# Keys' sums of squares as two split matmuls, with keys ahead of values in the steps

**Trace summary.** How to read it: one execution, slowest core, us unless ns; L and a number is a source line. 1 busy time by engine, 2 the same in 40 slices (tenths; PEclk the granted TensorE clock), 3 DMA queues, 4 the chain that set the end, 5 groups by cost and what they waited for, 6 DMA issues and landing times.

```text
span 768.4 us, 12409 instructions
## 1 busy us (share of the span) xinstructions
PE 747.4 (97%) x4631; PEld 628.8 (82%) x4631; DVE 496.2 (65%) x788; ACT 381.8 (50%) x960; POOL 497.1 (65%) x408
## 2 busy tenths in 40 slices
PE   5999999999999999999999999999999999999998
PEld 4879887777778766778889898898898898898986
DVE  3678666768777789758736646548348357366463
ACT  4633677778787789556233424334134233334220
POOL 2764358788888767619397956947857668659500
PEclk9999999999999999999999999999999999999999
DMA  9821011011010111170012122031111111111102
GB/s 284 303 75 42 1 42 42 2 42 43 2 43 1 57 56 56 39 220 4 1 55 59 52 88 77 1 110 56 52 59 55 55 55 56 55 60 50 55 1 96
DMA packets 21531, 48.09 MB, mean 63 GB/s; under 512 B 2032, under 2 KB 3568, under 8 KB 20960
## 3 DMA queue, kind: packets, MB, share of 16 engines
q1 hardware_dynamic: 21472, 47.31, 18.4%
HBM read 43.61 MB, written 1.84 MB: 59 GB/s over the span
## 4 chain that ended last, share of the span: by engine, by line
PE 80%; DVE 10%; ACT 3%; SPq 2%; issue 2%; DMA 2%; DVEq 0%; ACTq 0%
PE ps L307 24%; PE ps L309 22%; PE ps L308 22%; PE ps L629 4%; PE ps L612 3%; PE ps L645 2%; DVE tmp L1590 2%; DMA wv_raw<-in_wvT 2%; DVE blk L1595 2%; ACT prob L981 1%; SPq L362 1%; DVE h_lo L1223 1%; DVE u L1590 1%; SPq L361 1%; DVE nmax L1407 0%
## 5 line engine op out<-in xcount | busy, mean ns | idle before, releaser
L1813 POOL TENSOR_TENSOR prob<-prob,prec 112x1028 f32<-112x1028 f32 x64 | 91.4, 1450 | 33.3 <-DVE prec L1412 32.5
L1915 POOL TENSOR_TENSOR w_res<-w_raw,w_hi 128x512 fp32r<-128x512 f32 x56 | 90.7, 1631 | 32.1 <-ACT w_hi L842 31.5
L981 ACT ACTIVATE prob<-ps,nmax 112x257 f32<-112x257 f32 (+1 forms) x256 | 103.3, 431 | 14.7 <-DVE nmax L1407 14.4
L307 PE MATMUL ps<-ed_hi,h_hi 128*128 128x512 f32 x224 | 88.0, 393 | 1.1 <-DVE h_lo L1223 0.9
L1606 DVE SCALAR_TENSOR_TENSOR acc<-ps,wtok,acc 128x512 f32<-128x512 f32 x56 | 41.7, 748 | 72.8 <-PE ps L309 72.7
L308 PE MATMUL ps<-ed_lo,h_hi 128*128 128x512 f32 x224 | 87.2, 390 | 0.0
L309 PE MATMUL ps<-ed_hi,h_lo 128*128 128x512 f32 x224 | 87.2, 389 | 0.0
L308 PE MATMUL ps<-t_lo,w_hi 128*128 128x448 f32 x224 | 82.0, 366 | 0.0
L307 PE MATMUL ps<-t_hi,w_hi 128*128 128x448 f32 x224 | 81.9, 365 | 0.0
L1824 POOL TENSOR_TENSOR ed_lo<-ed_raw,ed_hi 128x512 fp32r<-128x512 f32 x32 | 40.8, 1306 | 53.4 <-ACT ed_hi L842 53.4
L1173 ACT ACTIVATE blk<-blk 128x896 f32<-128x896 f32 x28 | 26.7, 954 | 90.7 <-DVE blk L1590 90.7
(11 more groups left out here) (286 smaller groups left out, 2044.8 us busy)
## 6 DMA issues: line engine op xcount, KB each, us to landing
ed_raw<-in_wd SPq DMA_DIRECT2D x8, 1024.0 KB, 5.4
w_raw<-in_wg SPq DMA_DIRECT2D x7, 1024.0 KB, 5.5
w_raw<-in_wu SPq DMA_DIRECT2D x7, 1024.0 KB, 5.5
ctx_raw<-in_ctxT SPq DMA_DIRECT2D x8, 768.0 KB, 4.6
txt_raw<-in_ctx_txt SPq DMA_DIRECT2D x2, 944.0 KB, 6.8
X<-in_x SPq DMA_DIRECT2D x1, 1792.0 KB, 14.6
out<-acc SPq DMA_DIRECT2D x7, 256.0 KB, 2.0
wk_raw<-in_wkT SPq DMA_DIRECT2D x2, 512.0 KB, 5.4
```

What stands on the lines that cost most here:

```text
L307: pe.matmul(o, wh, xh, start=first, stop=False)
L981: act.activation(prob[g][:, r, k0:k1], ps[0:S, r, k0:k1], ACT.Exp, bias=nmax[:, g, r, kind:kind + 1], accum_out=psums[:, g, r, kind:kind + ...
L1813: pool.tensor_tensor(p, p, prec[:, g, :, kind:kind + 1].to_broadcast([S, R, k1 - k0]), ALU.mult)\
L1915: pool.tensor_tensor(results[u][i], sources[u][i], f(w_hi[u][i][:]), ALU.subtract).then_inc(w_lo_done[u], 1)
```

**Old kernel.**

- median of 3 runs: 770.7 us
- profiled execution, its time and its span: 770.44 us, 768.4 us
- granted clock of TensorE, whole span: 1.00
- busy over the span: PE, DVE, ACT, POOL: 97%, 65%, 50%, 65%
- 130 to 295 us: PE, DVE, ACT, POOL busy of 165.00 us: 161.94, 130.02, 133.52, 128.10 us
- ones times ksum, 16 records for 8 fp32 matmuls: 5.0 us, mean 392 ns
- ones times KXS, 16 records for 8 fp32 matmuls: 3.0 us, mean 269 ns
- starts of 512-column fp32r matmuls in a row (PE, about 53 us): 52.60, 52.84, 53.07, 53.30 us
- 40 to 290 us: POOL ksq waiting for ACT KR: 24.6 us in 15 waits

**Reference program.**

```python
def rms_norm(x, w, eps=EPS):
    return x * jax.lax.rsqrt(jnp.mean(x * x, axis=-1, keepdims=True) + eps) * w
...
q = rms_norm(linear(x, q_w, q_b), norm_q_w)
k = rms_norm(linear(ctx_txt, k_w, k_b), norm_k_w)
v = linear(ctx_txt, v_w, v_b)
k_img = rms_norm(linear(ctx_img, k_img_w, k_img_b), norm_k_img_w)
v_img = linear(ctx_img, v_img_w, v_img_b)
out = attention(q, k_img, v_img) + attention(q, k, v)
```

**Patch.** Each batch's square sums are rounded to fp32r by ScalarE (ks_hi, text part and image part apart), GpSimd subtracts that from the sums (ks_lo), and TensorE multiplies the ones with ks_hi and ks_lo, 376 columns each, instead of two fp32 matmuls of 258 and 118 columns. ks_lo and ks_hi lie where kx and kr0 lie, so they wait until the refinement of the batch before has read these. In the steps of the middle batches k2 and k3 come ahead of v0 and v1; in the last batch's steps s moves from behind v0 to ahead of v2. The first batch's s moves behind v2 and the last values.

```diff
-UNITS += [(u, 0) for u in ("k0", "k1", "k2", "k3", "v0", "v1", "s", "v2")] + [("vl",)]
+UNITS += [(u, 0) for u in ("k0", "k1", "k2", "k3", "v0", "v1", "v2")] + [("vl",), ("s", 0)]
...
-STEPS = [((u, b), (v, b)) for b in range(2, B - 1) for u, v in (("k0", "k1"), ("v0", "k2"), ("v1", "k3"), ("v2", "s"))]
-STEPS += [((u, B - 1), (v, B - 1)) for u, v in (("k0", "k1"), ("k2", "k3"), ("v0", "s"), ("v1", "v2"))]
+STEPS = [((u, b), (v, b)) for b in range(2, B - 1) for u, v in (("k0", "k1"), ("k2", "v0"), ("k3", "v1"), ("v2", "s"))]
+STEPS += [((u, B - 1), (v, B - 1)) for u, v in (("k0", "k1"), ("k2", "k3"), ("v0", "v1"), ("s", "v2"))]
...
             def square_sums(b):
                 o = begin(("s", b))
-                pe.wait_ge(k_sum, b + 1)
-                pe.wait_ge(txt_sum, 1 + max(0, b - TB + 1))
-                pe.matmul(ps[:, o, 0:IMGP], ones[:, :], ksum[:, :], start=True, stop=True)
-                pe.matmul(ps[:, o, IMGP:KEYS], ones[:, :], KXS[:, b, :], start=True, stop=True).then_inc(fill_mm, 1)
+                pe.wait_ge(ks_lo_done, 2 * b + 2)
+                pe.matmul(ps[:, o, 0:KEYS], ones[:, :], ks_hi[:, :], start=True, stop=False)
+                pe.matmul(ps[:, o, 0:KEYS], ones[:, :], ks_lo[:, :], start=False, stop=True).then_inc(fill_mm, 1)
...
+            def text_sums_split(b):
+                act.wait_ge(txt_sum, 1 + max(0, b - TB + 1))
+                if b:
+                    act.wait_ge(k_refined, b)
+                hi(ks_hi[:, IMGP:KEYS], KXS[:, b, :]).then_inc(ks_hi_done, 1)
+
+            def image_sums_split(b):
+                act.wait_ge(k_sum, b + 1)
+                hi(ks_hi[:, 0:IMGP], ksum[:]).then_inc(ks_hi_done, 1)
...
                 turned(n, 0)
                 turned(n, 1)
+                if g == 2 and b < B - 2:
+                    text_sums_split(b + 2)
+                if g == 3 and b < B - 3:
+                    image_sums_split(b + 2)
...
+            def text_sums_rest(b):
+                if b:
+                    pool.wait_ge(k_refined, b)
+                pool.wait_ge(ks_hi_done, 2 * b + 1)
+                pool.tensor_tensor(ks_lo[:, IMGP:KEYS], KXS[:, b, :], f(ks_hi[:, IMGP:KEYS]), ALU.subtract).then_inc(ks_lo_done, 1)
+
+            def image_sums_rest(b):
+                pool.wait_ge(ks_hi_done, 2 * b + 2)
+                pool.tensor_tensor(ks_lo[:, 0:IMGP], ksum[:], f(ks_hi[:, 0:IMGP]), ALU.subtract).then_inc(ks_lo_done, 1)
...
+                if g == 2 and b < B - 2:
+                    text_sums_rest(b + 2)
+                if g == 3 and b < B - 3:
+                    image_sums_rest(b + 2)
                 if n + 1 < N:
                     normalise(n + 1)
```

More of the change, by code:

```diff
@@ L122, in decoder @@
         ident = at("ident", 0, [P, P])
-        ones = at("ones", 512, [P, P])
+        ones = at("ones", 512, [P, P], F32R)
         col = at("col", 1024, [P, NCOLS])
@@ L146, in decoder @@
         kx, kr0, ka = (at(n, A1 + 20992 + 1504 * i, [P, KEYS]) for i, n in enumerate(("kx", "kr0", "ka")))
+        ks_lo, ks_hi = (at(n, A1 + 20992 + 1504 * i, [P, KEYS], F32R) for i, n in enumerate(("ks_lo", "ks_hi")))
         A2 = A1 + 25504
@@ L278, in decoder @@
             sem(n) for n in ("o4_hi_done", "o4_lo_done", "broadcast_mm", "x1_done", "ln1_var", "ln1_root"))
-        k_sum, k_root_done, k_fin = (sem(n) for n in ("k_sum", "k_root_done", "k_fin"))
+        k_sum, ks_hi_done, ks_lo_done, k_root_done, k_refined, k_fin = (
+            sem(n) for n in ("k_sum", "ks_hi_done", "ks_lo_done", "k_root_done", "k_refined", "k_fin"))
         wq_hi_done, wq_lo_done, xn1_done, xt1_hi_done, xt1_lo_done, t1_mm, q_sum, q_root_done, q_fin = (
@@ L554, in _ @@
             values(0, 1)
-            square_sums(0)
             values(0, 2)
             last_values()
+            square_sums(0)
             def transpose_x1(b):
@@ L584, in query_sums @@
                 pe.wait_ge(q_sum, h + 1)
-                pe.matmul(ps[:, o, 0:HALF], ones[:, :], qsum[h][:, :], start=True, stop=True).then_inc(fill_mm, 1)
+                pe.matmul(ps[:, o, 0:HALF], f(ones[:, :]), qsum[h][:, :], start=True, stop=True).then_inc(fill_mm, 1)
             keys(1, 0)
@@ L952, in _ @@
                 hi(wq_hi[i][:], wq_raw[i][:]).then_inc(wq_hi_done, 1)
+            text_sums_split(0)
+            image_sums_split(0)
             values_out(0, 2)
@@ L965, in _ @@
             keys_out(1, 3)
-            for c in range(C):
+            queries_out(0, 0)
+            text_sums_split(1)
+            image_sums_split(1)
+            for c in range(1, C):
                 queries_out(0, c)
@@ L1076, in attend @@
                 dense_out(STEPS[n][1])
+                if b == B - 3 and g == 2:
+                    image_sums_split(B - 1)
                 if g == 1 and b + 3 < B:
@@ L1281, in key_refine @@
                     dve.wait_ge(k_fin, 8 * b)
-                refine(ka[:], kr0[:], ka[:], kx[:]).then_inc(dve_own, 1)
-                dve.wait_ge(dve_own, own.next())
+                refine(ka[:], kr0[:], ka[:], kx[:]).then_inc(k_refined, 1)
+                dve.wait_ge(k_refined, b + 1)
             def key_norm(b, c):
@@ L1311, in q_norm @@
                 dve.scalar_tensor_tensor(qf, qf, qscale[:, c:c + 1], qa[h], ALU.mult, ALU.mult).then_inc(q_fin, 1)
-            dve.memset(ones[:], 1.0).then_inc(const_ones, 1)
+            dve.memset(f(ones[:]), 1.0).then_inc(const_ones, 1)
             def wk_rest(j):
@@ L1370, in _ @@
             ctx_rest(1)
-            key_mean(0)
             ln1_sums(1)
@@ L1375, in _ @@
                 lo(wq_lo[i][:], wq_raw[i][:], wq_hi[i][:]).then_inc(wq_lo_done, 1)
+            key_mean(0)
             xt1_rest(0)
@@ L1488, in attend @@
                     maxima(n + 2)
+                if STEPS[n][0] and STEPS[n][0][0] == "s":
+                    key_mean(STEPS[n][0][1])
                 if n == QSTEP:
@@ L1799, in _ @@
             pool.tensor_tensor(wv_lo[:], wv_raw[:], f(wv_hi[:]), ALU.subtract).then_inc(wv_lo_done, 1)
-            for b in range(2):
-                for c in range(C):
-                    key_squares(b, c)
             for c in range(C):
+                key_squares(0, c)
+            text_sums_rest(0)
+            image_sums_rest(0)
+            for c in range(C):
+                key_squares(1, c)
+            query_squares(0, 0)
+            text_sums_rest(1)
+            image_sums_rest(1)
+            for c in range(1, C):
                 query_squares(0, c)
@@ L1840, in attend @@
                     o_rest(0)
+                if g == 2 and b < B - 2:
+                    text_sums_rest(b + 2)
+                if g == 3 and b < B - 3:
+                    image_sums_rest(b + 2)
                 if n + 1 < N:
                     normalise(n + 1)
+                if g == 2 and b == B - 3:
+                    image_sums_rest(b + 2)
                 if b == B - 3 and g == 1:
```

**Estimate beforehand.** TensorE was taken to bound the kernel where the change acts. From 770.7 us, shorter sums gain 2.0 us and GpSimd's added work loses 0.3 us: 769.0 us predicted, range 766.3 to 772.3.

**Outcome.** New time over old: 1.0073, so slower.

The changed kernel takes 776.28 us (median of 4 runs, 775.86 to 777.29) against 770.9 us for the kernel before in the same comparison: a ratio of 1.0073, 95% interval 1.0061 to 1.0085. It is 5.4 us slower, outside the range that was forecast and on the other side.

What follows compares the result with a forecast made beforehand.

Steps and rivals of the forecast that it cites:

- GpSimd's loss: On GpSimd, ahead of the next step's normalisation: added subtraction, mostly offset by keys read earlier, taken as 0.3 us loss.
- TensorE's own order bounds this stretch: Between 130 and 295 us TensorE is busy 161.94 of 165.00 us, so only what lies in its order counts.
- The size of the new sum: On TensorE: two split matmuls of 376 columns take about 0.34 us, against 0.65 us for the first fp32 sum.
- the five middle sums gain next to nothing: In the five middle batches a shorter sum only waits longer for VectorE's copy: about 0.1 us each, 0.5 us in all.
- The last batch's sum: Moved ahead of the third transpose with a long unit behind it, it should give about 0.6 us.
- The 1.0 us forecast for the first two sums: In the first two batches the shorter sums on TensorE should give about 0.6 and 0.4 us.
- GpSimd had only 0.05 us to spare in one step: One GpSimd normalisation ends at 199.92 us and the transposes that need it start at 199.97, so GpSimd is tight.
- Its 0.74 us for the subtraction: A 258-wide subtraction on GpSimd costs about what its 0.74 us addition does.
- keys read earlier would give most of this back: GpSimd waited for keys in many steps, so reading them earlier returns most of its added cost, leaving 0.3 us loss.
- The strongest way to slower: Subtractions waiting for ScalarE push normalisation past the transposes by 0.5 to 1 us in five or six batches: 773 us.
- the chance given to a slower kernel: For the whole kernel: slower 0.24, against faster 0.48 and within 0.2% 0.28.

**Why the prediction was wrong.**

The forecast was 769.0 us, faster by 1.7; measured were 776.28 us, slower by 5.4. The main cause: in the fourth attention step of each of the first five batches GpSimd now has to wait for ScalarE's rounding and form the remainder of the image sums before it may normalise the next step's probabilities, and TensorE's transposes wait for these. With that remainder alone left out of five batches the kernel took 772.25 us, the first 21 steps of the attention took 148.14 instead of 151.55 us (147.34 before the change), and TensorE's waits for the probabilities fell from 4.9 to 0.4 us. The step of the forecast that failed is the one that put GpSimd's loss at 0.3 us.

Point by point:

- That TensorE's own order bounds this stretch was right. It was busy 161.94 of 165.00 us in the kernel before (130 to 295 us), so little of a wait put into its order is absorbed.
- The size of the new sum was right: 0.34 us estimated, and the two matmuls start 0.17 us apart. In the first batch the unit went from 0.65 to 0.34 us; the fp32 pair of 258 and 118 columns had held TensorE 3.8 times as long as one fp32r matmul over the 376 columns does (0.17 us). The Trainium skill, "FP8 and Floating Point Precision", section TensorE Precision Notes, has true fp32 as 4 passes through the array. The trace agrees, with 3.8.
- That the five middle sums gain next to nothing was right. The product behind them waits for VectorE's copy of the third transpose, and the saved time shows as five waits of 0.4 us for that copy, 2.0 us in all.
- The last batch's sum, moved ahead of the transpose, was forecast to give 0.6 us; the two steps around it took 0.8 us less. Most of that is the move and not the shorter sum: with the new order and the fp32 sums these steps took 0.5 us less. The steps after it gave 0.6 us back, most of it in one wait for ScalarE's copies that grew from 0.16 to 0.76 us.
- The 1.0 us forecast for the first two sums did not arrive. The first saved time at once, but its place is now close before the keys of batch 1, which need its PSUM bank, and VectorE reads it only behind two long subtractions: 0.76 us of wait for that reading and 0.34 us for the other bank. The new place makes the first of these waits, as it also stood there, with 0.7 us, when the sums went in as fp32. The second sum's saving went into a wait of 0.67 us for the queries' squares. GpSimd finished these at 82.55 us before and at 83.80 after, since the two new remainders (1.80 and 2.22 us) stand among them. The attention began 0.7 us later than before. What failed in this part is that only TensorE's time was counted, and not who must empty the bank.
- The term that decided it was the loss on GpSimd, taken as 0.3 us: with the rounding, the first 21 steps take 5.4 us more than with the new order alone (151.55 against 146.11 us). The forecast saw that GpSimd had only 0.05 us to spare in one step. But that is the second step of its batch, to which the change adds no remainder; in the fourth steps, where it adds the image sums', GpSimd had 0.4 to 1.4 us to spare. Its 0.74 us for the subtraction was right (0.75 measured in one of them). What the sum left out is the wait ahead of it, 0.53 us there, and the like in the step before: the remainder of the text sums waits for ScalarE, which rounds only behind its copies of that step's transposes, and GpSimd stood there for 10.2 us in five waits. It is a chain: squares, then ScalarE, then the remainder, then the normalisation. How much of its cost is the waiting and how much the added work, no run separates.
- That keys read earlier would give most of this back was too much. The new order alone took 770.26 us, with the first 21 steps shortened by 1.2 us to 146.11, and GpSimd early by 2.2 us where it had been early by 0.7. With the order of before and the rounding kept, the kernel took 780.75 us and these steps 154.96, 7.6 us more than before. So the new order took off 3.4 of the 7.6 us, less than half. Of the 5.4 us that the rounding adds to the new order, leaving out the image sums' remainder took back 3.4; of the other 2.0 us, 0.4 is a wait behind the text sums' remainder and 0.7 a wait for VectorE's reading of the sums, and the rest is not traced.
- The strongest way to slower, a normalisation pushed past the transposes by 0.5 to 1 us in five or six batches, was the one that came. It named the mechanism; the chance given to a slower kernel (0.24) and its size were too low. The five waits were 0.4 to 1.4 us long.
- Not foreseen at all: 1.3 us in the last step of the attention. There two 224-column subtractions of VectorE (0.38 us each alone) meet four operations of GpSimd in a row. They took 1.06 and 1.48 us before, and 3.48 and 0.38 us with the change, which delayed the last but one layer norm. The first starts 1.8 us into GpSimd's block in both, so no shift of the one against the other is seen, and the cause stays open. Holding GpSimd's block back moved the delay onto other VectorE operations, and the step took 5.24 us instead of 5.30; with the new order alone, with the rounding in the old order and without the image sums' remainder it took 3.99 us, as before (4.00). TensorE was busy 0.21 of the 2 us from 326 to 328 us in that wait, and its granted clock then fell to the lower level of 1.2 GHz (0.90, 0.50 and 0.74 of full in the next three stretches of 2 us, where it stayed at 1.00 before). That cost nothing that shows: from the next product to the end it is 444.5 us, and was 444.6.

**What to carry to other kernels.**

A remainder split costs the bottleneck engine less and puts a chain of two engines in front of whatever stands next in their orders. Before moving work off the busiest engine, write down what each receiving engine does next, who waits for that, and by how much it is early; here, in one step, it was 0.7 us early before the change, and the chain was 1.3 us long. A new order that gains slack can lose it again to an earlier link of the same split. A shorter unit is worth nothing where the next one waits for another engine's copy, and a freed time is lost again where a PSUM bank is emptied late.

**What the hardware showed.**

VectorE and GpSimd hold each other up. One 258-column product of GpSimd took 0.92 us before and 2.13 us after, when it started beside VectorE's 1536-column subtraction (179.59 to 182.42 us); that subtraction took 1.90 us on average before and 2.61 us after (110 to 290 us). These are two of VectorE's groups in that stretch, before and then after:

```profile
L1223 DVE TENSOR_TENSOR ctx_lo<-ctx_raw,ctx_hi 128x1536 fp32r<-128x1536 f32 x5 | 9.5, 1897 | 0.0
L1290 DVE SCALAR_TENSOR_TENSOR KR<-KX,col,ka 128x118 f32<-128x118 f32 x23 | 9.2, 400 | 0.0
```

```profile
L1246 DVE TENSOR_TENSOR ctx_lo<-ctx_raw,ctx_hi 128x1536 fp32r<-128x1536 f32 x5 | 13.1, 2612 | 0.0
L1313 DVE SCALAR_TENSOR_TENSOR KR<-KX,col,ka 128x118 f32<-128x118 f32 x23 | 18.7, 812 | 0.0
```

The copy of a transpose from PSUM, which has one input, kept its 0.62 us throughout. The Trainium skill, "SBUF — State Buffer", section Who interferes with whom, says that a VectorE instruction with two SBUF inputs contends with a GpSimd instruction that reads SBUF; section SBUF: two separate sides says that the one that starts first gets the ports that the two share for the whole instruction and the other blocks fully. The traces agree where GpSimd's block was held back: one-column operations of 0.16 us took 1.12 to 1.20 us beside GpSimd, about one of its four operations (4.99 us for four). They go beyond one instruction in the changed kernel: the 3.48 us of one subtraction is longer than one such operation and ends at 324.53 us, just behind the end of GpSimd's block of four (324.29 us), so there VectorE stayed out over more than one in a row.

The longer VectorE operations alone did not set the time. Without the image sums' remainder VectorE was busy 109.85 of the 125 us between 140 and 265 us, almost as with the change (110.83 us; before it was 95.42 us), and four of TensorE's five waits for the probabilities were gone all the same.
